# Scores that begin with a quarter of the keys, shares of the first duo chosen in the thirteenth quad, and a unit's two tail exponentials on VectorE

**Trace summary.** The page is one execution under the profiler, slowest core; times in us unless marked ns, Lnnn a source line. Parts: engine busy times, 40 slices in busy tenths (PEclk is TensorE's granted clock), DMA queues, the critical chain, the costliest instruction groups (busy, mean ns, idle before and its releaser), DMA issues. The chain is left out here.

```text
span 8629.0 us, 173032 instructions
## 1 busy us (share of the span) xinstructions
PE 7451.6 (86%) x59247; PEld 2111.2 (24%) x59247; DVE 3996.0 (46%) x15307; ACT 7581.9 (88%) x6027; POOL 1127.5 (13%) x1165
## 2 busy tenths in 40 slices
PE   4555888888999999999999999999999998898966
PEld 2442212222222222222222222222222221122224
DVE  5765333333334555555555555555553332333552
ACT  1224999999999999999999999999999999999941
POOL 2552111111111111111111111111100000000000
PEclk7777999999999999999999999999999999999977
DMA  6552111111111121111112111111100000000036
GB/s 197 157 149 71 46 46 45 50 51 47 49 46 50 50 56 54 53 51 50 49 54 56 52 50 50 51 54 54 51 21 10 12 11 7 12 10 11 21 89 211
DMA packets 508076, 486.07 MB, mean 56 GB/s; under 512 B 229657, under 2 KB 411481, under 8 KB 506722
## 3 DMA queue, kind: packets, MB, share of 16 engines
q0 software_dynamic: 92880, 304.42, 12.3%
q1 hardware_dynamic: 414354, 170.70, 7.7%
HBM read 401.66 MB, written 73.33 MB: 55 GB/s over the span
## 5 line engine op out<-in xcount | busy, mean ns | idle before, releaser
L947 ACT ACTIVATE e<-sc 128x1536 f32<-128x1536 f32 x5376 | 7279.0, 1655 | 133.9 <-PE sc L878 129.0
L897 PE MATMUL acc<-e,v_cur 128*9 128x512 f32 x32256 | 4305.9, 598 | 29.8 <-DVE acc_sb L829 29.8
L878 PE MATMUL sc<-b_unit,a_cur 32*128 32x512 f16 x16384 | 2166.2, 386 | 567.8 <-ACT e L947 541.9
L878 PEld LDWEIGHTS sc<-b_unit,a_cur 32*128 32x128 f16 x16384 | 537.1, 91 | 4444.9 <-ACT e L947 4043.2
L579 POOL DMA_INDIRECT corners<-table,idx_st x873 | 839.5, 962 | 4784.0 <-ACT e L947 4484.9
L897 PEld LDWEIGHTS acc<-e,v_cur 128*9 128x9 f32 x32256 | 485.9, 88 | 976.3 <-issue 943.0
L603 DVE SCALAR_TENSOR_TENSOR val<-corners,w_st,val 128x128 f32<-128x128 f32 x2619 | 712.8, 345 | 8.1 <-DVE f_lg L1073 3.1
L829 DVE COPY acc_sb<-acc 128x512 f32<-128x512 f32 x129 | 89.1, 691 | 1022.1 <-PE acc L897 1005.2
L526 PE MATMUL cf_ps_t<-ident,cf_val 128*128 128x128 f32 x1152 | 174.1, 310 | 257.6 <-DVE cf_val L447 160.0
L501 ACT COPY cf_val_t<-cf_ps_t 128x512 f32<-128x512 f32 (+1 forms) x96 | 44.4, 479 | 393.3 <-PE cf_ps_t L526 279.7
L626 DVE TENSOR_TENSOR t_out<-misc,xt 128x128 f32<-128x128 f32 x96 | 28.0, 292 | 674.0 <-PE misc L658 674.0
(11 more groups left out here) (368 smaller groups left out, 4847.2 us busy)
## 6 DMA issues: line engine op xcount, KB each, us to landing
table<-pix SPq DMA_DIRECT2D x8, 2304.0 KB, 13.6
ew<-in_ew SPq DMA_DIRECT2D x16, 1024.0 KB, 7.8
ew<-in_ew SPq DMA_DIRECT2D x64, 256.0 KB, 6.7
corners<-table,idx_st POOLq DMA_INDIRECT x873
x_ch<-in_x SPq DMA_DIRECT2D x4, 2048.0 KB, 9.3
qn<-q SPq DMA_DIRECT2D x64, 128.0 KB
ctx<-ctx_t SPq DMA_DIRECT2D x128, 64.0 KB, 1.9
out<-e_exp SPq DMA_DIRECT2D x32, 256.0 KB, 2.1
```

The lines of the kernel that those rows point to most:

```text
L878: last = self.nc.tensor.matmul(self.sc[k % self.SC][:, i, :], self.a[rows, t * P:(t + 1) * P], self.bst[u % 2][rows, :], start=True, stop= ...
L897: last = self.nc.tensor.matmul(self.acc[32 * h:32 * h + self.E1, :], self.v[:, t, h, :], self.e_of(j)[:, i, :], start=(t == 0), stop=(t == ...
L947: self.nc.scalar.activation(self.e_of(j)[:], self.sc[k % self.SC][:, 0:width, :], ACT.Exp, scale=1.0 / HD ** 0.5).then_inc(self.exp_done, 1)
```

**Timings so far.**

| what | value |
|---|---|
| time, median of 3 runs | 8630.04 us (8621.01 to 8637.52) |
| the profiled execution, its own time | 8630.76 us |
| its span in the trace | 8629.0 us |
| busy ACT | 7581.9 us (88%) |
| busy PE | 7451.6 us (86%) |
| busy DVE | 3996.0 us (46%) |
| exponentials of three slabs | x5376, 7279.0 us busy |
| exponentials of two slabs | x128, 169.0 us busy |
| PE clock granted, mean share of full speed | 0.957 |

**Computes.**

```python
# attention of one image and head; S = 4096 tokens, D = 8
q = qz_ring(heads + rx_theta)                 # cosines and their running products
scores = einsum('bhsd,bhtd->bhst', q, q) / sqrt(D)
ctx = einsum('bhst,bhtd->bhsd', softmax(scores), q)

# experts: each of 64 experts takes its 8 best tokens of an image
probs = softmax(x @ gate_w.T + gate_b, axis=tokens)
topv, topi = top_k(probs over tokens, 8)
pooled[b, e] = sum over k of topv * x[topi]
out = gelu(pooled @ weight1) @ weight2
outputs[topi] += out * topv
```

**Change tried.** Four things change.

1. The last round of the first convolution takes only its first two token tiles through the normalisation and the cosines. The other two are added up and stored, and the main stage loads them again and does that work inside its first quad.
2. The main stage turns and copies the first quarter of the keys, and then the scores begin. The other three quarters are staged between the steps of the first unit.
3. A unit has 42 steps of three slabs. Its last two slabs are scores of their own into the shared bank. In quads 0 to 11 DVE scales them out of the bank and works out the exponential in ten instructions each (whole part, fraction, a polynomial of six coefficients, whole part shifted into the exponent). In quads 12 to 15 ACT does two exponentials of one slab each, after steps 3 and 5.
4. The first duo's shares are chosen in quad 13 on DVE, with one exponential of 128 x 4096 on ACT. In the experts stage PE turns them and pools image 0 between the items of the last feed-forward step, and pools image 1 before the second duo's shares are chosen.

```diff
-    UNIT_STEPS = -(-SLABS // WIDE)
+    UNIT_STEPS, TAIL = divmod(SLABS, WIDE)

+    def tail_pe(self, pe, qd, u, i):
+        m, slab = self.misc, self.UNIT_STEPS * self.WIDE + i
...
+        m.pe_take(pe)
...
+        m.pe_give(self.nc.tensor.matmul(m.bank[:], self.a[rows, t * P:(t + 1) * P], self.bst[u % 2][rows, :], start=True, stop=True))
+        self.tail_given[u] = m.p

+    def tail_in_dve(self, dve, i):
+        m = self.misc
+        m.dve_take(dve)
+        m.dve_give(self.nc.vector.tensor_scalar(self.e_tail[:, i, :], m.bank[:], LOG2E / HD ** 0.5, None, ALU.mult))
+        m.dve_wait_given(dve)

+    def tail_fraction_dve(self, dve, n, i):
+        v, x = self.nc.vector, self.e_tail[:, i, :]
+        st = Steps(dve, self.tail_dv, self.tail_base(n, i))
+        st.link(v.tensor_scalar(self.whole[:], x, WHOLE, None, ALU.add))
+        st.link(v.scalar_tensor_tensor(out=x, in0=self.whole[:], scalar=WHOLE, in1=x, op0=ALU.subtract, op1=ALU.subtract))
+        st.link(v.tensor_scalar(self.acc_sb[:], x, EXP2[-1], EXP2[-2], ALU.mult, ALU.add))
+        st.link(v.tensor_tensor(self.acc_sb[:], self.acc_sb[:], x, ALU.mult))
+        return st

+    def tail_power_dve(self, dve, st, i):
+        v, x, bits = self.nc.vector, self.e_tail[:, i, :], self.whole[:].bitcast(I32)
+        for c in EXP2[-3::-1]:
+            st.link(v.scalar_tensor_tensor(out=self.acc_sb[:], in0=self.acc_sb[:], scalar=c, in1=x, op0=ALU.add, op1=ALU.mult))
+        st.link(v.tensor_scalar(bits, bits, 255, 23, ALU.bitwise_and, ALU.logical_shift_left))
+        st.link(v.scalar_tensor_tensor(out=x, in0=self.acc_sb[:], scalar=1.0, in1=self.whole[:], op0=ALU.add, op1=ALU.mult))

     def values(self, pe, g, qd, tail_ready):
...
+        if t == self.UNIT - 1:
+            tail_ready(u)

+    TAIL_AFTER = (3, 5)
     def quad_act(self, act, qd, between=lambda: None, tails=None):
...
+            if (u, j) == (3, 21):
+                between()
...
+            if tails and j in self.TAIL_AFTER:
+                i = self.TAIL_AFTER.index(j)
...
+                act.wait_ge(self.misc.full, tails(u) + i)
+                self.nc.scalar.activation(self.e_tail[:, i, :], self.misc.bank[:], ACT.Exp,
+                                          scale=1.0 / HD ** 0.5).then_inc(self.misc.free, 1)

     # VectorE, a pair of units in a convolution quad
                 conv.turned_dve(dve, 0)
+                at.tail_in_dve(dve, 0)
                 conv.sample_dve(dve, n + LEAD, 1, st, 2)
                 conv.turned_dve(dve, 1)
+                at.tail_in_dve(dve, 1)
...
                 if with_ffn:
                     ffn.gate_norm_dve(dve, m, m, 2)
+                tail = at.tail_fraction_dve(dve, 2 * n, 0)
+                at.tail_power_dve(dve, tail, 0)
                 conv.product_dve(dve, n + LEAD, 0)
...
                     at.stage_dve(dve, qd + 1, p)
+                tail = at.tail_fraction_dve(dve, 2 * n, 1)
+                at.tail_power_dve(dve, tail, 1)
                 conv.product_dve(dve, n + LEAD, 1)

     # VectorE, start of the main stage
+        misc.start(0)
+        first_part(0)
...
+            read(0, 0)
+            finish(0, 0)
+            first_part(1)
+            first_part(2)
+            conv.before_dve(dve)

     # TensorE, experts
+        turn_shares(0, range(0, 4))
+        for i in range(2):
+            ffn.item_pe(pe, LAST, i)
+        turn_shares(0, range(4, CHUNKS))
+        pool(0)
+        for i in range(2, ffn.parts):
...
+        pool(1)
+        pe.wait_ge(s_ready, 1)
+        turn_shares(1, range(CHUNKS))
+        pool(2)
+        pool(3)
```

More of the change, by code:

```diff
@@ L388, in _ @@
     def _(sp):
-        with sp.Fori(0, ROUNDS) as i:
+        with sp.Fori(0, ROUNDS - 1) as i:
             sp.wait_ge(t1_ready, i)
@@ L396, in _ @@
                 store_ring(sp, d, q, i * (W * P) + t * P, t, stored)
-        sp.wait_ge(stored, ROUNDS * PER_ROUND)
+        i = ROUNDS - 1
+        sp.wait_ge(t1_ready, i)
+        sp.dma_start(xt[:], token_tiles(d.x_tok, i, W)).then_inc(x_in, 16)
+        sp.wait_ge(q_ready, i + 1)
+        for t in range(2):
+            store_ring(sp, d, q, i * (W * P) + t * P, t, stored)
+        sp.wait_ge(t1_ready, i + 1)
+        sp.dma_start(token_tiles(d.t1, i, W), t1[:]).then_inc(stored, 16)
+        sp.wait_ge(stored, i * PER_ROUND + 48)
     @block.gpsimd
@@ L453, in sample, with product, phases @@
             stage((n + W) % (2 * PAIRS), j)
+        def product(i, h0, h1):
+            src = ps_y[:, h0:h1, 0:2 * P].rearrange("p h (t c) -> p h t c", t=2)
+            shape = lambda x: x[:, 2 * h0:2 * h1, :].rearrange("p (h t) c -> p h t c", t=2)
+            return v.tensor_tensor(shape(t1), src, shape(xt), ALU.add)
+        def phases(w, st):
+            layer_norm(nc, st, xn[:, 0:w, :], t1[:, 0:w, :], stat if w == W else stat2, w, 1e-5)
+            st.link(v.tensor_tensor(ph[:, 0:w, :], xn[:, 0:w, :], theta_phases(r, w), ALU.add))
+            cosine(nc, st, *(x[:, 0:w, :] for x in (ph, tmp, tmp2, tmp3)))
+            heads = lambda x: x[:, 0:w, :].rearrange("p t (h d) -> p (t h) d", d=HD)
+            cosine_ring(nc, st, heads(q), cum[:, 0:w * HEADS, :], heads(ph))
+            dve.sem_inc(q_ready, 1)
         def finish(i, st):
@@ L638, in ring_dve, with before_sp, before_dve, before_store_sp @@
         cosine_ring(nc, st, heads(self.q), self.cum, heads(self.ph))
-        dve.sem_inc(self.q_ready, 1)
+    def before_sp(self, sp, n):
+        sp.dma_start(self.t1[:], token_tiles(self.d.t1, n)).then_inc(self.before_in, 16)
+    def before_dve(self, dve):
+        dve.wait_ge(self.before_in, 16)
+        st = Steps(dve, self.before_dv)
+        self.phases_dve(st)
+        assert st.n == self.BEFORE_STEPS, st.n
+    BEFORE_STEPS = 45
+    def before_store_sp(self, sp, n):
+        sp.wait_ge(self.before_dv, self.BEFORE_STEPS)
+        for t in range(2):
+            store_ring(sp, self.d, self.q, n * 256 + t * P, t, self.before_stored)
+        sp.wait_ge(self.before_stored, 32)
     GROUPS = ((0, 4), (4, 8), (8, 9))
@@ L1128, in hidden_dve, with turned_z_dve @@
     def hidden_dve(self, dve, n):
+        self.turned_z_dve(dve)
+        for c in range(0, 4, self.chunks):
+            self.chunk_dve(dve, c)
+    def turned_z_dve(self, dve):
         v, m, w = self.nc.vector, self.misc, self.w
@@ L1131, in hidden_dve, with chunk_dve @@
         m.dve_give(v.tensor_copy(self.zf_t[:], m.bank[0:HD + 1, 0:w * P]))
-        for c in range(0, 4, self.chunks):
-            m.dve_take(dve)
-            m.dve_give(v.tensor_scalar(self.h_t[:, c:c + self.chunks, :].rearrange("p c t -> p (c t)"), m.bank[:], 0.0, None, ALU.max))
+    def chunk_dve(self, dve, c):
+        v, m = self.nc.vector, self.misc
+        m.dve_take(dve)
+        m.dve_give(v.tensor_scalar(self.h_t[:, c:c + self.chunks, :].rearrange("p c t -> p (c t)"), m.bank[:], 0.0, None, ALU.max))
     def outcome_dve(self, dve, n):
@@ L1213, in stage_main, with tails @@
     assert FFN_PAIRS == PAIRS - 2 * UNITS
+    def tails(kind, with_ffn, first):
+        uses = [at.TAIL + 1 + ((ffn4.items if u else ffn.GATE_ITEMS) if kind == "last" else
+                               (ffn.items + ffn.GATE_ITEMS) * (u in with_ffn) + 2 * (u % 2)) for u in range(UNITS)]
+        return lambda u: first + (sum(uses[0:u]) + 1)
     @block.sync
     def _(sp):
-        for p in range(QPAIRS):
+        for p in range(at.PARTS - 1):
             at.load_q(sp, 0, p)
+            if p == 0:
+                conv.before_sp(sp, LEAD - 1)
         sp.sem_inc(at.ctx_stored[1], 16)
+        conv.before_store_sp(sp, LEAD - 1)
+        at.load_q(sp, 0, at.PARTS - 1)
         def load_ffn(qd, u, m):
@@ L1293, in _ @@
                 continue
+            if "first" in kind:
+                conv_quad(q0, with_ffn, ffn0)
+                continue
             with sp.Fori(q0, q1) as qd:
@@ L1325, in _ @@
         act.sem_inc(at.exp_done, at.SC)
-        with act.Fori(0, QUADRUPLES // 4) as i:
+        with act.Fori(0, CONV_END // 4) as i:
             for s in range(4):
                 at.quad_act(act, 4 * i + s)
+        for q0, q1, kind, with_ffn, misc0, per, _ in SEGMENTS:
+            if "conv" not in kind:
+                assert q1 == q0 + 1
+                at.quad_act(act, q0, lambda: choice.exp_act(act) if "choice" in kind else None, tails(kind, with_ffn, misc0))
     @block.vector
@@ L1336, in _, with first_part, by_scalar @@
         at.init_dve(dve)
[L1337 to L1343, removed]
+        def first_part(part):
+            at.stage_dve(dve, 0, part)
+            at.staged_dve(dve, 0, part)
+            if part == 0:
+                at.unit_dve(0, 0)
             at.switch_a_dve(dve, 0, part, first=True)
-        for part in range(at.PARTS - 1):
             at.first_v_dve(part)
-        st = Steps(dve, conv.dv)
-        for c in range(4):
-            conv.sample_dve(dve, LEAD, 0, st, c)
+        misc.start(0)
+        first_part(0)
+        def by_scalar():
```

(164 more changed lines are left out.)

251 lines of the change are left out of this document (163 added, 88 removed).

**Effect.** New time over old: 1.025, so slower.

The kernel became slower: 8840.79 us (median of 8 runs, 8833.3 to 8846.36) against 8619.94 us before (median of 8, 8616.06 to 8637.52), a ratio of 1.025 with a 95% interval of 1.0239 to 1.0261. The profiled execution took 8836.96 us, its span is 8835.2 us. In the profile after, the exponentials are L1056, the scores L979, the values L999, DVE's copy of the finished sums L887, PE's item for a tail score L940, DVE's intake of it L952, its arithmetic L959 to L971, the products' addition L658.

What follows compares the result with a forecast made beforehand. The prediction took ACT's exponentials to bound the main stage. It summed gains of 45 (tails), 35 (start) and 24 (end) less 8 us of costs to 96 us, and forecast 8534 us, range 8485 to 8582.

Steps and rivals of the forecast that it cites:

- the term of 45 us for the tails that leave ScalarE: Main stage: gain taken as remaining from at most 86 us over 96 units, after waits of PE for bank or tail.
- 86 us gain: Main stage: upper limit for tails leaving ACT in 96 units, 0.9 us each, before any waits of PE.
- The strongest way to a slower kernel: Main stage: DVE chain stops PE 2.4 us in each of 96 units, 230 us, ending near 8723 us; slower had chance 0.04.
- The start: First exponential 30 us earlier, perhaps 10 us from the convolution's shortened last round, late quarters take 5 back: 35 us gain.
- The late quarters: Start of the main stage: staging the later key quarters takes back 5 us of the gain.
- The end: Pooling of image 1 (13.88 us) and 10.31 us of waiting for its tokens leave the chain: about 24 us gain.
- The cost in quads 12 to 15: Loss of 8 us: 4 us for the wide exponential in quad 13, about 4 us for split tails in quads 12 to 15.
- Durations: DVE's tail work: eleven operations per slab at up to 692 ns, about 7.3 us, 14.6 us per unit, DVE near 80% busy.

**Why the prediction was wrong.**

The prediction was 8534 us, a gain of about 96 us; the kernel lost about 220 us.

**The main cause.** VectorE's tail work in the eight quads that also carry the convolution and the feed-forward net made TensorE, and through it ScalarE, wait. With those tails given to ScalarE, and everything else of the change kept, these quads took 3809.7 us instead of 4035.4 us, and the kernel 8610.24 us instead of 8840.79 us. The two more score items per unit that TensorE has since the change were kept there, so they are not the cause of the 225.7 us that came back. The rest of the change, together, is then worth 0.1% against the kernel before.

**The step that failed** is the term of 45 us for the tails that leave ScalarE. The prediction judged the waits that VectorE's tail work would bring by one place, the 5.9 us for which VectorE idled ahead of each addition of the convolution's product, and set 7.3 us of work against it. From this it kept 45 us of an 86 us gain, for the convolution alone and the stretch with the feed-forward net alike. In quads 1 to 3, with the convolution alone, 10.3 us were gained in 24 units, 0.4 us each (no run changed these quads alone). In the 64 units with the feed-forward net (quads 4 to 11) 259.2 us were lost, 4.05 us each. The place with the least slack was another: the chain from the turned context over the ring phases (the normalisation and the cosines for the convolution's new tokens) to the small feed-forward input needs 23 us of VectorE, and in 24 of the 32 pairs of units it ended only 0.5 to 1.0 us before TensorE wanted its result. The change put two intakes of tail scores from the shared bank ahead of it, 1.4 us of work and 3.3 us of waiting for the scores in the pair that was read. TensorE then waited 128.2 us for this input. That wait did not depend on the length of the arithmetic: with the arithmetic on 8 of 512 columns it was 128.3 us; with the ring phases moved ahead of the intakes it was 19.7 us.

**Amount and place.** Both count. With the arithmetic cut to 8 columns (one run, these quads 3893.8 us) 141.6 us of the 225.7 us came back, and the waits for the product's bank, the turned gate input and the tail itself, 34.0, 24.7 and 24.2 us, were gone. The first of these is the place that the prediction did look at. The other 84.1 us stayed with the intakes and the short instructions, so TensorE's 128.3 us of waiting for the feed-forward input were not all lost time. With only the odd units' tails given to ScalarE (one run) these quads took 3846.6 us: 188.8 us came back, and the even units' tails brought only 36.9 us more, though the work is the same in amount. The odd half holds the long chain. With the ring phases moved ahead of the intakes only 54.7 us came back, as TensorE then waited 78.7 us to hand over the second tail score. In the changed kernel VectorE was busy 72% of these quads. Its spare time was there, but not in front of the instructions that TensorE waited for. An engine works its queue in order, and TensorE does too, so a late VectorE result also holds back scores that do not need it. The Trainium skill states this order for both (PSUM — Partial Sum Buffer, section "Engine vs sequencer instructions"): the queues of ScalarE, VectorE and GpSimd are strictly first in, first out, and matmuls start and complete in program order. The trace agrees: the scores behind the 4.55 us wait for the feed-forward input were issued only after it.

**What is not explained.** 33.5 us of the loss stayed with all tails of these quads on ScalarE. TensorE's waits for the copy of the finished sums are part of what stayed: 51.1 us there, 51.8 us in the changed kernel, 5.3 us before. What brought them was not tried.

**What each wait cost beyond itself.** The granted clock over these quads was 0.95 against 0.99. The stretches at the lower of its two levels, 1.2 instead of 2.4 GHz, add up to 379 us of 4035 us in the trace, against 55 us of 3776 us. Over the 8 us around the end of a 4.55 us wait the granted clock was 0.60 on average, eight matmuls of the values took 1.90 us instead of 1.05 us, and the next two exponentials began 2.37 us apart instead of 1.34 us. Averaged over the 24 pairs that don't end a quad, the step with the wait was 3.9 us longer than before and the two behind it 1.4 us together. The Trainium skill (TensorE: Matmul & The Clock Gate, in its list of terms) puts the penalty of a throttled stretch at its length times the share of the clock that is withheld; by that rule 379 us at half clock would be an estimate of 190 us, against 27 us before. The trace bears out the direction, but no run here separates the clock from the waits that go with it, or shows how much of the slow time was hidden behind the exponentials.

**The strongest way to a slower kernel** was named, with the right mechanism: TensorE stopped by the VectorE chain, 2.4 us in each of 96 units, which less the 0.9 us gained is a loss of 1.5 us per unit, 8723 us in all. It was given a chance of 0.04 at most. The loss was 4.05 us per unit where the feed-forward net runs, and there was none in quads 1 to 3.

**The start** was put at a gain of 35 us. The first exponential came 52.0 us earlier, but quad 0 then took 33.9 us longer, most of it in its second and third unit (86.1 and 65.8 us instead of 58.0 and 57.3 us), where VectorE has the late quarters, the deferred ring work and the first tails. The net is 18.1 us. The late quarters alone had been put at 5 us.

**The end** was put at a gain of 24 us, and 68.8 us were saved. Pooling image 1 and its transfer left the chain, as said, and the time from the last feed-forward result to the last pooling fell from 82.0 to 45.3 us. Another 29.4 us came off the stretch from the last exponential to that result, which the prediction did not look at. These are readings of the two traces; no run tests them alone.

**The cost in quads 12 to 15** was put at 8 us and was 44.2 us. ScalarE's idle time for scores in these quads grew from 22.5 to 59.8 us. One wait of TensorE, 13.4 us for the context's transfer in quad 13, issued behind the new loading of the shares, is new and held ScalarE up for 12.4 us. The rest is spread over the units, and wasn't tried alone. Start, end and these quads had been put at 51 us together and brought 42.7 us (18.1 + 68.8 - 44.2): close, but only because large errors of either sign cancel.

**Durations** were right: the new operations of 512 columns took 692 ns, and those of one source out of SBUF 418 to 428 ns. VectorE's busy time grew by 13.6 us per unit ((2918.2 - 2050.9) / 64), against 14.6 us forecast, and its share to 72%, against nearly 80%, as the stretch became longer. The Trainium skill (VectorE: DVE Perf Modes, section on the TRN2 errata) gives 691 ns for a two-source fp32 operation of 512 elements, and the trace agrees (692 ns). The price of the work was known; what it would hold up was not.

**What to carry to other kernels.**

Before work is put on an engine that looks half idle, list every result of it that another in-order engine waits for, with the time by which it is ready too early; work put ahead of the one with the least margin is the first to be paid for, whatever the mean load is. The others follow: here the length of the arithmetic cost 141.6 us at other places than the tightest one. Count an intake at its own duration plus the wait for its producer. Test a gain in the stretch where it is easiest and in the one where it is hardest as two terms: here the same edit went with a gain of 0.4 us per unit in one and a loss of 4.05 us in the other.

**What was not expected of the hardware.**

The granted clock of the eight quads fell from 0.99 to 0.95 though TensorE was busy 89% of them, with 331 us of waits for VectorE in 4035 us where there were 34 us in 3776 us. In all 32 pairs of units it fell to the lower level during the wait for the feed-forward input or within 0.2 us of its end, also in the eight where this wait lasted only 2.1 to 2.3 us. It also fell at all 24 waits of 1.7 to 1.8 us ahead of a tail score, for VectorE to empty the shared bank, during them or within 1.4 us of their end. With the ring phases moved ahead of the intakes, the wait for the feed-forward input was under 1.2 us and no low clock followed at that place; it fell in all 32 pairs at the new wait of 2.3 to 2.7 us instead.
